# GpSimd's preparation ahead of the context's weighing, and the first turn and gate of linear attention in other banks

## The edit

On GpSimd, in stage 1, the preparation comes directly behind the maxima's split, ahead of the weighing of the context. In stage 3, head 0's normed queries are turned into pair 0, where the values were, ahead of the second queries' projection; head 0's gate is projected into pair 0 behind that projection, ahead of the loop. ScalarE's copies of both, and GpSimd's split of the first gate's weights, move with them.

```diff
--- before.py
+++ after.py
@@ -405,10 +405,10 @@
                 pool.drain()
                 for h in range(NH):
                     split_maxima(h)
+                    if h in PREPARED_AFTER:
+                        prepare(PREPARED_AFTER[h])
                     if h >= 3:
                         weigh_ctx(h - 3)
-                    if h in PREPARED_AFTER:
-                        prepare(PREPARED_AFTER[h])
                     if h >= 2:
                         add_ctx(h - 2)
                     if h == NH - 2:
@@ -1781,9 +1781,11 @@
 
         def turn_q(h):
             pe.wait_ge(self.q_normed, h + 1)
-            if h + 1 < LH:
+            if h == 0:
+                pe.wait_ge(self.v_copied, 2)
+            elif h + 1 < LH:
                 pe.wait_ge(self.q_conved, h + 2)
-            turn(pair[3], lambda c: self.normed[0][:, c, :], self.q_turned)
+            turn(pair[3 if h else 0], lambda c: self.normed[0][:, c, :], self.q_turned)
 
         def turn_k(h):
             pe.wait_ge(self.k_normed, h + 1)
@@ -1808,7 +1810,9 @@
 
         def project_gate(h):
             pe.wait_ge(self.g_split, h + 1)
-            if h + 1 < LH:
+            if h == 0:
+                pe.wait_ge(self.q_T_done, 1)
+            elif h + 1 < LH:
                 pe.wait_ge(self.v_copied, h + 2)
             else:
                 pe.wait_ge(self.q_T_done, LH)
@@ -1874,15 +1878,17 @@
         sum_decay()
         project_k(1)
         rows_k(0)
+        turn_q(0)
         project_q(1)
-        turn_q(0)
+        project_gate(0)
         for n in self.STEPS[2:LH + 1]:
             if live(n - 1):
                 rows_q(n - 1)
             turn_k(n - 2)
             if live(n - 1):
                 rows_k(n - 1)
-            project_gate(n - 2)
+            if n > 2:
+                project_gate(n - 2)
             score(n - 2)
             key_values(n - 2)
             if live(n):
@@ -1956,7 +1962,7 @@
             if h >= 1:
                 act.wait_ge(self.scored, h)
                 act.wait_ge(self.q_dec_done, h)
-            act.activation(self.q_T[:, :], self.pair[3][:, :], ACT.Identity, scale=self.norm_col[:, 0:1],
+            act.activation(self.q_T[:, :], self.pair[3 if h else 0][:, :], ACT.Identity, scale=self.norm_col[:, 0:1],
                            bias=self.norm_col[:, 1:2]).then_inc(self.q_T_done, 1)
 
         def silu_gate(h):
@@ -2015,10 +2021,11 @@
         silu(0, 1, self.k_conved, self.k_acted)
         tap(1, 1, 1, self.k_projected, self.k_rowed, self.k_tapped)
         high_gate(0)
+        q_transposed(0)
         tap(1, 0, 3, self.q_projected, self.q_rowed, self.q_tapped)
         norm_k(0)
         silu(1, 0, self.q_conved, self.q_acted)
-        q_transposed(0)
+        silu_gate(0)
         silu(1, 1, self.k_conved, self.k_acted)
         exp_mix(0)
         for n in self.STEPS[2:LH]:
@@ -2027,7 +2034,8 @@
             k_transposed(n - 2)
             if live(n):
                 high_k(n)
-            silu_gate(n - 2)
+            if n > 2:
+                silu_gate(n - 2)
             if n % 2 == 0 and live(n):
                 high_v(n // 2)
             if live(n - 1):
@@ -2243,8 +2251,8 @@
         low("q", self.wq[1], self.q_high, self.q_split, 2)
         low("k", self.wk[1], self.k_high, self.k_split, 2)
         power(0, 0, self.q_var, self.q_normed, self.q_rstd)
+        low("gate", self.wg[0], self.g_high, self.g_split, 1)
         power(0, 1, self.k_var, self.k_normed, self.k_rstd)
-        low("gate", self.wg[0], self.g_high, self.g_split, 1)
         rows_k(0)
         mask(0)
         power(1, 0, self.q_var, self.q_normed, self.q_rstd)
```

## The computation

```python
# stage 1: softmax attention, 16 heads of 16, 1024 tokens
Xn = layernorm(X) * ln_w + ln_b
Q, K, V = split(Xn @ W_in);  Q, K = rope(Q), rope(K)
probs = softmax(Q @ K.T / sqrt(16));  out = (probs @ V) @ W_out + X
# stage 2: mixture of 8 experts over 1024 tokens
# stage 3: linear attention, 16 heads of 128
q, k, v = h @ Wq, h @ Wk, h @ Wv
beta = sigmoid(h @ Wb + bb);  gate = silu(h @ Wg)
q = layernorm(silu(causal_dwconv(q)));  k = layernorm(silu(causal_dwconv(k)))
S = (1 - b) * S + b * outer(v_t, k_t);  o_t = S @ q_t      # token by token
out = (o * gate) @ Wo
# stage 4: mixture of 16 experts (top 4) and a shared one
```

## Baseline

| what | value |
|---|---|
| time, median of 3 | 1092.18 us (1090.41 to 1092.77) |
| profiled execution, its own time | 1089.38 us |
| its span | 1087.6 us |
| TensorE busy | 1027.9 us (95%) |
| VectorE busy | 789.9 us (73%) |
| ScalarE busy | 674.4 us (62%) |
| GpSimd busy | 505.2 us (46%) |
| splits of the maxima for heads 7, 8, 9, 10, 11 start at | 122.60, 135.47, 147.30, 159.07, 170.03 us |
| TensorE waits for GpSimd's split at head 8 | 1.21 us |
| ScalarE's table loads around the first gate | 1.28 us each, at 454.32 and 457.24 us |

### Its profile

How to read it: one execution, slowest core, us unless ns; L and a number is a source line. 1 busy time by engine, 2 the same in 40 slices (tenths; PEclk the granted TensorE clock), 3 DMA queues, 4 the chain that set the end, 5 groups by cost and what they waited for, 6 DMA issues and landing times. The chain is left out here.

```text
span 1087.6 us, 18619 instructions
## 1 busy us (share of the span) xinstructions
PE 1027.9 (95%) x6437; PEld 810.1 (74%) x6437; DVE 789.9 (73%) x1789; ACT 674.4 (62%) x1235; POOL 505.2 (46%) x457
## 2 busy tenths in 40 slices
PE   7999999989999997799999999999889999999997
PEld 5433333347788986699988998899789778888997
DVE  5789989936766856898999989999567465333843
ACT  4478878856644346788787887787456344333454
POOL 3243331214058561667777677767506000537544
PEclk9989999999999998899999999999999999999999
DMA  3533434205214300362113221221011123555100
GB/s 92 90 64 58 74 45 72 74 2 175 78 63 137 54 1 11 113 193 64 55 64 102 70 64 54 87 75 41 4 36 28 44 57 89 158 157 164 65 20 20
DMA packets 80633, 79.28 MB, mean 73 GB/s; under 512 B 29320, under 2 KB 67676, under 8 KB 80540
## 3 DMA queue, kind: packets, MB, share of 16 engines
q1 hardware_dynamic: 80228, 77.66, 27.0%
q10 hardware_dynamic: 312, 0.43, 0.3%
HBM read 65.51 MB, written 1.28 MB: 61 GB/s over the span
## 5 line engine op out<-in xcount | busy, mean ns | idle before, releaser
L682 ACT ACTIVATE attn_probs<-attn_rows_k 128x512 f32<-128x512 f32 x256 | 134.6, 606 | 39.0 <-PE attn_rows_k L533 38.5
L770 DVE TENSOR_REDUCE attn_row_max<-s_sum 128x1 f32<-128x512 f32 x171 | 112.0, 683 | 17.0 <-PE s_sum L519 14.3
L533 PE MATMUL attn_rows_k<-attn_q_stack,attn_k_stack 50*128 50x512 f32 x256 | 96.1, 463 | 5.7 <-ACT attn_probs L682 5.6
L2865 DVE TENSOR_TENSOR late_mids<-late_mids,late_bank 128x512 f32<-128x512 f32 (+1 forms) x50 | 34.4, 687 | 78.4 <-PE late_bank L67 75.4
L65 PE MATMUL late_bank<-net_x_part_low,late_w_T 128*128 128x512 f32 (+1 forms) x192 | 77.9, 406 | 0.0
L66 PE MATMUL late_bank<-net_x_part_low,late_w_T 128*128 128x512 f32 (+1 forms) x192 | 76.1, 396 | 0.0
L67 PE MATMUL late_bank<-net_x_part_low,late_w_T 128*128 128x512 f32 (+1 forms) x192 | 76.0, 396 | 0.0
L519 PE MATMUL s_sum<-attn_k_stack,attn_q_stack 48*128 48x512 f32 x171 | 72.8, 469 | 2.3 <-DMA attn_q_stack<-s_part 1.3
L1530 POOL TENSOR_TENSOR gold_mids<-gold_mids,s_later 128x512 f32<-128x512 f32 x32 | 52.0, 1663 | 46.2 <-DMA s_later<-gold_weights 46.2
L2770 ACT ACTIVATE late_mids<-late_bank 128x512 f32<-128x512 f32 (+1 forms) x50 | 29.9, 597 | 69.6 <-PE late_bank L67 69.6
L2966 POOL TENSOR_TENSOR late_mids<-late_mids,late_raw_w_T_last 128x512 f32<-128x512 f32 x22 | 29.2, 1350 | 90.5 <-DMA late_raw_w_T_last<-top_weights 88.5
(11 more groups left out here) (459 smaller groups left out, 3504.0 us busy)
## 6 DMA issues: line engine op xcount, KB each, us to landing
lin_mix<-decay_sums SPq DMA_DIRECT2D x16, 512.0 KB, 4.0
lin_q_dec<-decay_sums SPq DMA_DIRECT2D x16, 512.0 KB, 5.1
s_later<-gold_weights SPq DMA_DIRECT2D x16, 256.0 KB, 3.5
attn_k_stack<-s_part SPq DMA_DIRECT2D x30, 128.0 KB, 3.5
s_raw_ring<-in_L_ffn_Wg SPq DMA_DIRECT2D x12, 256.0 KB, 2.8
s_raw_ring<-in_L_ffn_Wu SPq DMA_DIRECT2D x12, 256.0 KB, 3.1
attn_q_stack<-s_part SPq DMA_DIRECT2D x32, 64.0 KB, 2.4
gold_raw_w_down<-in_L_ffn_Wd SPq DMA_DIRECT2D x1, 2048.0 KB, 13.0
```

The lines of the kernel that those rows point to most:

```text
L533: pe.matmul(ps_k[n % 3][:, :], k_stack[rows, h % SLOTS, t * P:(t + 1) * P], q_stack[rows, h % SLOTS, :], start=True, stop=True).then_inc(s ...
L682: act.activation(probs[:, kk % PB, side * HALF:(side + 1) * HALF], ps_k[n % 3][:, :], ACT.Exp)\
L770: dve.tensor_reduce(row_max[:, tile, half:half + 1], ps_q[n % 3][:, :], axis=AX, op=ALU.max)\
```

## Expected

VectorE's row maxima were taken to bound attention, and TensorE's wait for the convolution, then the gate, linear attention's start. 1092.2 minus 2 gave about 1090.2, with surviving linear gain 1090.0 us, range 1086.5 to 1093.2.

## Measured

Change in run time: -0.33%.

| what | before | after |
|---|---|---|
| time, median of 20 | 1092.80 us (1088.31 to 1098.54) | 1089.84 us (1084.77 to 1094.01) |
| ratio | | 0.9967, 95% interval 0.9953 to 0.9981 |
| profiled execution, its own time | 1089.38 us | 1089.47 us |
| its span | 1087.6 us | 1087.7 us |
| VectorE busy | 789.9 us | 786.6 us |

The kernel is faster by 0.33%, 3.6 us by the ratio (the medians differ by 3.0 us). Single executions of either kernel spread over some 10 us, and the two that were profiled happen to have the same span. So the total of the two traces says nothing here. The stages do: each is measured from an event inside the kernel, so that what came earlier by chance does not count.

What follows compares the result with a forecast made beforehand.

Steps and rivals of the forecast that it cites:

- the 3 us for the three heads: Attention, heads 3, 7, 8: preparation ending about 4 us before the combine saves 1 us per head, 3 us in all.
- the price of the reciprocal: Attention: VectorE's reciprocal, 0.19 us, now falls inside GpSimd's preparation and may wait up to 1.2 us each time; net gain about 2.
- I count zero net for this part: Linear attention's start: scores 0.9 us earlier, but holes in TensorE's work may double the scores' and key-values' 3.7 us; net zero.
- the way to slower: Three reciprocals wait 1.2 us each and scores run at half clock, 3.7 us net of 0.9: 1094.5 us; slower's chance 0.15.
- the likeliest case: Whole kernel: attention gains 2 us, linear attention zero net, about 1090.2; 1090.0 with the surviving linear gain; faster's chance 0.43.

## Review

### Why the prediction was partly right

The kernel became faster by 0.33% by the ratio, 3.6 us, with medians of 1092.80 and 1089.84 us; the forecast was 1090.0 us, in a range of 1086.5 to 1093.2. The time was met, but the gain behind it was forecast as 2.2 us, from a start of 1092.2 us, and two of its terms were off in opposite directions. That the time came within 0.2 us is in part luck.

**The main cause of the gain is in attention, and was named.** Behind heads 3, 7 and 8 GpSimd prepares later heads (five operations, 6.2 to 6.3 us). This ran until VectorE wanted its next combine of the row maxima, since it stood behind a weighing that waits for VectorE's reciprocal. With only the preparation moved ahead of the weighing the kernel took 1088.0 us against 1094.31, ratio 0.9947 (0.9926 to 0.9968); with only the change in linear attention the ratio was 1.0000 (0.9983 to 1.0018). The stretch over the three heads shrank from 79.8 us to 76.6 us (77.0 with the attention part alone), and the combines behind these heads took 0.17 us. The preparation now ends 3 us ahead of the combine and not 4, as was forecast: at its new place it first waits some 1 us for a DMA.

**How the time was lost differs from head to head.** The forecast had the combine wait behind all three heads. It did behind heads 3 and 8 (1.22 and 1.24 us for 0.17 us), where it came just after GpSimd had begun its last operation. Behind head 7 it came 0.07 us before that and took 0.17 us; there GpSimd ran on and split the maxima late, and TensorE stood. The timeline of the kernel before shows it:

```profile
133.29 0.17 DVE L776 TENSOR_TENSOR attn_whole_max<-attn_row_max 128x8 f32<-128x8 f32 x1
133.36 1.28 POOL L359 TENSOR_TENSOR s_part<-s_later,s_part 128x512 fp32r<-128x512 f32 x1
...
135.81 0.20 POOL L369 TENSOR_TENSOR attn_max_tok<-attn_whole_max,attn_max_tok 128x8 fp32r<-128x8 f32 x1
...
136.06 0.28 PE L494 MATMUL attn_turn<-net_ident,attn_max_tok 128*16 128x128 f32 x1 [1.21 <-POOL attn_max_tok L369]
```

Each way cost about 1.0 us: 12.0 us from this combine to the next, where an undisturbed head takes 10.95. So the 3 us for the three heads were sized rightly (3.2 measured).

**The step that failed in attention is the price of the reciprocal.** The forecast let the reciprocal, now inside the preparation, "wait up to 1.2 us each time", which took 1 us off the gain. In the changed kernel the first came at 85.46, in the middle of a GpSimd operation from 84.56 to 85.84, and took 0.19 us, as on a free GpSimd; so did the two behind heads 7 and 8. The combine has two inputs in SBUF (the two halves of the row maxima), the reciprocal one. But one input is no guarantee. In linear attention of the kernel before, a VectorE operation on the variances with one SBUF input took 0.17 us at 430.38, and 1.46 us beside a GpSimd operation:

```profile
454.69 1.91 POOL L2232 TENSOR_TENSOR lin_v_dec<-lin_v_rows,lin_mix 128x1024 f32<-128x1024 f32 x1
...
455.18 1.46 DVE L2141 TENSOR_SCALAR lin_var_eps_k<-lin_mean_var_k 128x8 f32<-128x8 f32 x1
```

The Trainium skill, in "SBUF — State Buffer", section "SBUF: two separate sides", says that GpSimd and a VectorE operation in a 2-port perf mode, or with two SBUF inputs beside a GpSimd operation that reads SBUF, exclude each other for a whole instruction, whichever starts first. By that rule the combine waits, and this trace agrees, 1.22 us against 0.17 us. That the reciprocal did not wait, 0.19 us, agrees with it as well. Whether a 2-port mode is what made the third operation wait is not shown by any run here.

**The step that failed in linear attention is "I count zero net for this part".** The change turns head 0's queries and projects its gate earlier, and the scores were expected 0.9 us earlier for it. In the changed kernel they were 1.0 us earlier (22.2 us behind the start of the first queries' normalising, against 23.2). In the kernel with this part alone they were not: 23.8 us, with the lower clock on the first turn too. The half clock on the scores and key-values was named as the way to slower, at 3.7 us, and left out of the likeliest case. It came in both traces of kernels with this part as it is: 3.75 and 2.68 us for 1.95 and 1.73 in the changed kernel, 2.75 us more; 3.39 and 1.73 us in the one with this part alone. The third queries' tap then came 1.2 and 1.5 us later than before.

That the clock is the cause is shown by one trace each of two further kernels: with idle TensorE time ahead of the scores filled by matmuls that nothing reads, the scores started at the same distance, took 2.02 us, and the tap came 2.4 us earlier than in the changed kernel; with the gate's projection put back right ahead of the scores it came 1.9 us earlier. In the kernel before, the lower clock lay on the turns ahead of the gate's projection (1.9 us each). From there TensorE worked without a break up to the scores, and this work brought the clock from 0.50 at 452 to 1.00 at 454. In the changed kernel TensorE stood idle for 2.60 us in that place, and the scores began at 0.50. The Trainium skill, in "TensorE: Matmul & The Clock Gate", section "HAM oscillation — how this bites in real kernels", tells of a matmul kernel whose short bursts between waits for a DMA each start at the lower clock again. Here it was one such burst, the scores behind 2.60 us of idling; the clock was down from 446 on, ahead of that wait.

**One sum of the forecast does not come out.** The way to slower was put at 1094.5 us. Its own terms, three reciprocal waits of 1.2 us against the 3 us gained, and 3.7 us net of 0.9 for the half clock, give 1092.2 + 0.6 + 2.8 = 1095.6 us.

**What stays open.** The stretches give -3.2 + 1.2 = -2.0 us, the ratio -3.6 us (-5.1 to -2.1). For the attention part alone they give -2.8 to -3.1 us, and the ratio -5.8 us (-8.1 to -3.5), so there the timed gain is larger than the waits that the traces show. The granted clock of the timed executions tells where the rest lies. In the 33 of the kernel before, the time falls with the mean clock of the execution, by 7.1 us per 0.01 on a straight line. On that line 1091.9 us belong to 0.980, the mean clock of the 12 with the attention part alone, and these took 1088.3 us on average. By this estimate 3.6 us of the gain come at the same clock, near the length of the waits. The other 1.9 us go with a clock that was 0.980 on average instead of 0.977. Why it was higher is open: a drop behind the late splits was seen in one trace of the old order in four and in none of four of the new order, which is too few to say.

In the pair of traces the gain is hidden altogether. The changed kernel lost 2.6 us ahead of head 3's combine, where its instructions are in the same order as before, at a granted clock of 0.80 against 0.89 from 54 to 82 us, and 1.1 us behind the last queries' turn in linear attention, where the order is the same too. Two further traces of the kernel before had the same low clock in that early stretch (0.80 and 0.79), so this is no mark of the change.

### What to carry to other kernels

When two engines can block each other, look at where the long operations of the one stand against the short, chain-carrying operations of the other, and move the long ones directly behind the last of those. Before charging a short operation a wait, look for one of its kind beside a long one in the trace: here the combine and the operation on the variances waited, and the reciprocal did not. Before filling an early hole of TensorE with work from later, look at what that work stood in front of: where it was what brought the clock up ahead of a critical group, the group may lose more by the clock than it gains by its earlier start. And where single executions spread more than the change is worth, measure stages from an event inside the kernel.

### What the runs showed of the hardware

Whether a given gap brings TensorE's clock down is partly chance. Behind the last head of linear attention every trace has the same wait of 3.27 us. The first matmul behind it, with the attention part alone and with the holes filled:

```profile
788.50 0.38 PE L65 MATMUL late_bank<-late_down_T 128*128 128x256 f32 x1 [3.27 <-DVE late_down_T L2565]
```

```profile
789.12 0.58 PE L65 MATMUL late_bank<-late_down_T 128*128 128x256 f32 x1 [3.27 <-DVE late_down_T L2578]
```

At 0.38 us the granted clock is 1.00 (788.5 to 789.5), at 0.58 us it is 0.50 (789 to 790). Of eight traces four had the lower clock at this matmul, on kernels that are the same from there on. Those four took 296.6 to 298.0 us from it to the end, the others 295.1 to 296.6. Likewise the turn behind an idle time of 3.6 us ran at full clock in the changed kernel (1.09 us for 8 matmuls) and at half in the one with the linear part alone (1.97 us). This is one source of the spread between executions of one kernel.
